# A recommendation tower: one table less in the last look-up unit, tables split in other pieces and another order

### What does this kernel compute?

```python
e = jnp.stack([tbl_0[ids[:, 0]], tbl_1[ids[:, 1]],
...
tbl_25[ids[:, 25]]], axis=1)                       # 512 x 26 x 128
combined = jnp.concatenate([e, r_dense_x[:, None, :]], axis=1)   # 512 x 27 x 128
interact = jnp.einsum('bfd,bgd->bfg', combined, combined)
z = interact[:, _TRIU_I, _TRIU_J]                  # 351 pairs, np.triu_indices(27, k=1)
h = jnp.concatenate([z, r_dense_x], axis=1)        # 512 x 479
h = jnp.maximum(h @ W_top1 + b_top1, 0.0)          # 512
h = jnp.maximum(h @ W_top2 + b_top2, 0.0)          # 256
y = h @ W_top3                                     # 512 x 1
```

### What does the change do?

- Unit 5 looks up feature 0 alone; feature 2 is gathered for tiles 1 to 3, with 65 gathers in all in place of 62.
- The second half of the first table (4 of 8 chunks) is split into high and low parts too; its first half stays fp32.
- The subtraction that makes the low part is done in two halves, with one-hot rows between them.
- The ring of VectorE's one-hot rows has 6 buffers instead of 5.
- The id rows are laid out on the host once for each of the 128 partitions, instead of one row being read 128 times; the first load of them is issued before ScalarE waits for `ones`.
- Table 1 is loaded before the first table's second half, table 2 before the id rows of unit 1.
- Layer 2 of tile 1 is issued half before and half after the grams of tile 2; the second half of layer 2 of tile 2 comes after the last transposes of tile 3, which now end in groups of 3 and 1.

```diff
 UNITS = [((1, 8), 0), ((9, 10), 0), ((18, 19), 0), ((20, 22), 0), ((25,), 0),
-         ((0, 2), 1)]
+         ((0,), 1)]
 FRONT = sum(first == 0 for _, first in UNITS)
 
 CHUNKS = [8, 8, 8, 8, 8, 10]
@@ -36,9 +36,12 @@
 BY_ACT = 5
 BY_DVE = [[c for c in range(n) if c != BY_ACT] for n in CHUNKS]
 HOTS = [sum(len(cs) for cs in BY_DVE[:u]) for u in range(len(UNITS) + 1)]
-RAWS, TABLE_RING, RING_DVE = 3, 4, 5
+
+SPLITS = [1, 0] + list(range(2, TABLES))
+RAWS, TABLE_RING, RING_DVE = 3, 4, 6
 WARM_UP = 12
 
+HALF = CHUNKS[0] // 2 * 128
...
+            return whole[:, HALF:] if k == 0 else raw[(k - 1) % RAWS][:, 0:chunks_of[k] * DIM]
...
-                sizes = [4, 4, 4, 2, 1]
+                sizes = [4, 4, 4, 3, 1]
...
-            eng.dma_start(id_rows[u][:, :], bass.AP(onehot_ids.tensor, sum(size[:u]), [[0, P], [1, size[u]]])
-                          ).then_inc(id_rows_loaded[u], 16)
+            eng.dma_start(id_rows[u][:, :], onehot_ids[:, sum(size[:u]):sum(size[:u + 1])]).then_inc(id_rows_loaded[u], 16)
...
+                    sp.wait_ge(lo_ready, SPLITS.index(k - RAWS) + 1)
                 sp.dma_start(raw[(k - 1) % RAWS][:, 0:chunks_of[k] * DIM], rows).then_inc(table_loaded[k], 16)
 
+            first_rows = tables[LOOKED_UP[0]].rearrange("(p c) d -> p (c d)", c=chunks_of[0])
             sp.dma_start(ids_sb[:, :, :], ids_tiles).then_inc(ids_loaded, 16)
-            load_table(0)
+            sp.dma_start(whole[:, 0:HALF], first_rows[:, 0:HALF]).then_inc(table_loaded[0], 16)
             load_table(1)
+            sp.dma_start(whole[:, HALF:], first_rows[:, HALF:]).then_inc(rest_loaded, 16)
+            load_table(2)
             load_id_rows(sp, 1)
-            load_table(2)
             load_table(3)
             sp.dma_start(dense_t[:, :, :, :], dense).then_inc(dense_loaded, 16)
             for u in range(2, len(UNITS)):
...
-                        if k == 0 and c == 0:
-                            pe.wait_ge(table_loaded[0], 16)
-                        if k == 0 and c == CHUNKS[0] // 2:
-                            pe.wait_ge(rest_loaded, 16)
-                        if k > 0 and c == 0:
-                            pe.wait_ge(hi_ready, k)
-                            pe.wait_ge(lo_ready, k)
-                        if k == 0:
+                        if k == 0 and c < CHUNKS[0] // 2:
+                            if c == 0:
+                                pe.wait_ge(table_loaded[0], 16)
                             mm = pe.matmul(to, whole[:, c * DIM:(c + 1) * DIM], hot.bitcast(F32)[:, i * width:(i + 1) * width],
-                                           start=(c == 0), stop=(c == CHUNKS[u] - 1))
-                        else:
-                            j = (k - 1) % TABLE_RING
-                            pe.matmul(to, table_hi[j][:, c * DIM:(c + 1) * DIM], hot[:, i * width:(i + 1) * width],
-                                      start=(c == 0), stop=False)
-                            mm = pe.matmul(to, table_lo[j][:, c * DIM:(c + 1) * DIM], hot[:, i * width:(i + 1) * width],
-                                           start=False, stop=(c == CHUNKS[u] - 1))
+                                           start=(c == 0), stop=False)
+                            continue
+                        begin = 0 if k > 0 else CHUNKS[0] // 2
+                        if c == begin:
+                            pe.wait_ge(hi_ready, SPLITS.index(k) + 1)
+                            pe.wait_ge(lo_ready, SPLITS.index(k) + 1)
+                        cols = slice((c - begin) * DIM, (c - begin + 1) * DIM)
+                        pe.matmul(to, table_hi[(k - 1) % TABLE_RING][:, cols], hot[:, i * width:(i + 1) * width],
+                                  start=(c == 0), stop=False)
+                        mm = pe.matmul(to, table_lo[(k - 1) % TABLE_RING][:, cols], hot[:, i * width:(i + 1) * width],
+                                       start=False, stop=(c == CHUNKS[u] - 1))
...
+            layer_2(1, 0)
 
             grams(2)
-            layer_2(1, 0)
...
             layer_2(2, 0)
+            turn_groups(3, range(4, GROUPS[3]))
             layer_2(2, 1)
-            turn_groups(3, range(4, GROUPS[3]))
...
+            def mask_table(k):
+                n, source = SPLITS.index(k), table_rows(k)
+                dve.wait_ge(table_loaded[k] if k > 0 else rest_loaded, 16)
+                if n >= 2:
+
+                    dve.wait_ge(hi_ready, n - 1)
+                dve.tensor_scalar(upper[n % 2].bitcast(U32)[:, 0:source.shape[1]], source.bitcast(U32), HIGH_BITS, None,
+                                  ALU.bitwise_and).then_inc(upper_ready, 1)
+
+            def rest_of_table(k, half):
+                n, source = SPLITS.index(k), table_rows(k)
+                width = source.shape[1] // 2
+                cols = slice(width * half, width * (half + 1))
+                dve.wait_ge(upper_ready, n + 1)
+                if k >= TABLE_RING:
+
+                    dve.wait_ge(hot_dve_used, HOTS[unit_of[k - TABLE_RING] + 1])
+                rest = dve.tensor_tensor(table_lo[(k - 1) % TABLE_RING][:, cols], source[:, cols], upper[n % 2][:, cols],
+                                         ALU.subtract)
+                if half == 1:
+                    rest.then_inc(lo_ready, 1)
+
             def split_table(k):
-                n, width = k - 1, chunks_of[k] * DIM
-                from_raw, up = raw[n % RAWS], upper[n % 2]
-                dve.wait_ge(table_loaded[k], 16)
-                if n >= 2:
-
-                    dve.wait_ge(hi_ready, n - 1)
-                dve.tensor_scalar(up.bitcast(U32)[:, 0:width], from_raw.bitcast(U32)[:, 0:width], HIGH_BITS, None,
-                                  ALU.bitwise_and).then_inc(upper_ready, 1)
-                dve.wait_ge(upper_ready, n + 1)
-                if n >= TABLE_RING:
-
-                    dve.wait_ge(hot_dve_used, HOTS[unit_of[k - TABLE_RING] + 1])
-                dve.tensor_tensor(table_lo[n % TABLE_RING][:, 0:width], from_raw[:, 0:width], up[:, 0:width],
-                                  ALU.subtract).then_inc(lo_ready, 1)
+                mask_table(k)
+                rest_of_table(k, 0)
+                rest_of_table(k, 1)
+
+            def unit_and_tables(u, a, b):
+
+                make_hot(u, range(0, 2))
+                mask_table(a)
+                rest_of_table(a, 0)
+                make_hot(u, range(2, 3))
+                rest_of_table(a, 1)
+                make_hot(u, range(3, 5))
+                mask_table(b)
+                rest_of_table(b, 0)
+                make_hot(u, range(5, 6))
+                rest_of_table(b, 1)
+                make_hot(u, range(6, 7))
...
             make_hot(0, range(0, 4))
             split_table(1)
+            split_table(0)
             make_hot(0, range(4, 7))
             split_table(2)
             split_table(3)
-            make_hot(1, range(0, 4))
-            split_table(4)
-            make_hot(1, range(4, 7))
-            split_table(5)
-            make_hot(2, range(0, 4))
-            split_table(6)
-            make_hot(2, range(4, 7))
-            split_table(7)
-            make_hot(3, range(0, 4))
-            split_table(8)
+            unit_and_tables(1, 4, 5)
+            unit_and_tables(2, 6, 7)
+            make_hot(3, range(0, 2))
+            mask_table(8)
+            rest_of_table(8, 0)
+            make_hot(3, range(2, 4))
+            rest_of_table(8, 1)
             make_hot(3, range(4, 7))
-            make_hot(4, range(0, 4))
-            split_table(9)
+            make_hot(4, range(0, 2))
+            mask_table(9)
+            rest_of_table(9, 0)
+            make_hot(4, range(2, 4))
+            rest_of_table(9, 1)
             make_hot(4, range(4, 7))
-            split_table(10)
...
+            move_h2(1)
 
             move_gram(dve, copy, gram_dve, 2, (0, 1))
-            move_h2(1)
...
+            load_id_rows(act, 0)
             act.wait_ge(ones_ready, 1)
-            load_id_rows(act, 0)
             act.activation(touched[:, :], ones[:, 0:1], ACT.Abs)
 
             act.wait_ge(minus_ready, len(row_id))
             make_hot(0)
             copy_upper(1)
+            copy_upper(0)
...
-            move_groups(act, copy, xt_act, 3, range(3, 4))
+            move_groups(act, copy, xt_act, 3, range(3, GROUPS[3]))
             move_h2(2)
-            move_groups(act, copy, xt_act, 3, range(4, GROUPS[3]))
...
-        "onehot_ids": np.concatenate(id_rows),
+        "onehot_ids": np.broadcast_to(np.concatenate(id_rows), (P, sum(len(r) for r in id_rows))),
```

More of the change, by code:

```diff
@@ L90, in dlrm_tower @@
         raw = [sb(f"raw{i}", [P, in_ring(RAWS, i)]) for i in range(RAWS)]
-        upper = [sb(f"upper{i}", [P, in_ring(2, i)]) for i in range(2)]
+        upper = [sb(f"upper{i}", [P, max(chunks_of[k] for k in SPLITS[i::2]) * DIM]) for i in range(2)]
         table_hi = [sb(f"table_hi{i}", [P, in_ring(TABLE_RING, i)], F32R) for i in range(TABLE_RING)]
```

(64 more changed lines are left out.)

### Where does the old version spend its time?

One profiled execution on the slowest core, in us unless ns is written; L12 is line 12 of the kernel. 1 busy time (PEld: TensorE's weight loads), 2 busy tenths in 40 slices (PEclk: granted clock), 3 DMA queues, 4 the chain that ended last, 5 costly groups with the idle time before them and its releaser, 6 DMA issues.

```text
span 111.1 us, 2529 instructions
## 1 busy us (share of the span) xinstructions
PE 102.9 (93%) x1034; PEld 87.5 (79%) x1034; DVE 72.2 (65%) x136; ACT 55.9 (50%) x100; POOL 66.7 (60%) x69
## 2 busy tenths in 40 slices
PE   5978999999999899999999999999799999899892
PEld 5943657888678568689998899989699897868970
DVE  5489999999999987999952356332265422085211
ACT  4083076993995775979704353451263523272021
POOL 2788777877877877777777777776777300000000
PEclk9999999999999999999999999999999999999999
DMA  1799999999785411111211111211121100000000
GB/s 46 196 416 385 371 339 340 242 356 341 267 280 164 175 50 47 47 32 47 62 55 55 47 53 55 63 47 53 47 71 53 47 0 0 6 0 6 0 0 1
DMA packets 6121, 13.51 MB, mean 122 GB/s; under 512 B 1919, under 2 KB 2687, under 8 KB 6110
## 3 DMA queue, kind: packets, MB, share of 16 engines
q1 hardware_dynamic: 3982, 9.03, 24.3%
q0 software_dynamic: 1984, 4.07, 12.0%
q10 hardware_dynamic: 144, 0.26, 1.1%
HBM read 13.35 MB, written 0.00 MB: 120 GB/s over the span
## 4 chain that ended last, share of the span: by engine, by line
PE 55%; DVE 20%; issue 11%; DMA 6%; ACT 5%; SPq 1%; DVEq 0%; ACTq 0%
PE bank_a L340 14%; DVE hot_dve L508 12%; PE bank_m L381 10%; PE bank_m L392 6%; DMA raw<-in_table 6%; DVE upper L518 5%; PE bank_m L301 4%; PE bank_m L303 4%; PE bank_a L349 4%; PE bank_t L320 3%; PE bank_m L373 3%; PE bank_t L400 2%; PE bank_a L301 1%; PE bank_a L358 1%; DVE table_lo L524 1%
## 5 line engine op out<-in xcount | busy, mean ns | idle before, releaser
L258 POOL DMA_INDIRECT x<-in_table,ids_sb x62 | 66.0, 1065 | 20.0 <-issue 18.3
L508 DVE TENSOR_SCALAR hot_dve<-id_rows,row_id 128x1024 fp32r<-128x1024 int16 (+2 forms) x44 | 27.6, 683 | 3.1 <-DMA id_rows<-in_onehot_ids 1.8
L301 PE MATMUL bank_a<-hot_dve,table_hi 128*128 128x512 f32 x49 | 20.9, 427 | 1.0 <-DVE hot_dve L508 0.5
L303 PE MATMUL bank_a<-hot_dve,table_lo 128*128 128x512 f32 x49 | 19.1, 391 | 0.0
L340 PE MATMUL bank_a<-xt 128*64 128x54 f32 x512 | 15.8, 223 | 1.3 <-issue 0.7
L340 PEld LDWEIGHTS bank_a<-xt 128*64 128x64 f32 x512 | 15.3, 138 | 2.0 <-issue 1.0
L498 DVE COPY gram<-bank_a 32x216 f32<-32x216 f32 (+1 forms) x24 | 10.7, 448 | 8.3 <-PE bank_a L340 7.9
L644 ACT CAST table_hi<-upper 128x1024 fp32r<-128x1024 f32 (+1 forms) x10 | 10.9, 1091 | 6.0 <-DVE upper L518 5.8
L623 ACT COPY gram<-bank_a 32x216 f32<-32x216 f32 (+1 forms) x24 | 9.4, 391 | 8.3 <-PE bank_a L340 7.6
L301 PEld LDWEIGHTS bank_a<-hot_dve,table_hi 128*128 128x128 f32 x49 | 9.2, 188 | 5.0 <-issue 2.0
L524 DVE TENSOR_TENSOR table_lo<-raw,upper 128x1024 fp32r<-128x1024 f32 (+1 forms) x10 | 12.8, 1279 | 0.3
(11 more groups left out here) (50 smaller groups left out, 113.7 us busy)
## 6 DMA issues: line engine op xcount, KB each, us to landing
raw<-in_table SPq DMA_DIRECT2D x8, 512.0 KB, 7.3
raw<-in_table SPq DMA_DIRECT2D x2, 640.0 KB, 4.0
x<-in_table,ids_sb POOLq DMA_INDIRECT x62, 2.8
id_rows<-in_onehot_ids SPq DMA_DIRECT2D x3, 256.0 KB, 9.7
w1p_sb<-in_w_pairs SPq DMA_DIRECT2D x1, 756.0 KB
whole<-in_table SPq DMA_DIRECT2D x2, 256.0 KB, 5.4
w_sb<-in_w SPq DMA_DIRECT2D x1, 512.0 KB
id_rows<-in_onehot_ids ACTq DMA_DIRECT2D x1, 256.0 KB, 4.8
```

Source lines behind the costliest of these rows:

```text
L258: pool.indirect_dma_start(x[t % 2][:, s - min(K_OF[t % 2::2]), :], None, tables[f][:, :], bass.IndirectOffsetOnAxis(ap=ids_sb[:, t, f:f + ...
L301: pe.matmul(to, table_hi[j][:, c * DIM:(c + 1) * DIM], hot[:, i * width:(i + 1) * width], start=(c == 0), stop=False)
L303: mm = pe.matmul(to, table_lo[j][:, c * DIM:(c + 1) * DIM], hot[:, i * width:(i + 1) * width], start=False, stop=(c == CHUNKS[u] - 1))
L508: dve.tensor_scalar(hot_dve[n % RING_DVE][:, 0:width], id_rows[u][:, :], row_id[CHUNKS[u]][:, c:c + 1], None, ALU.is_equal).then_inc(hot_d ...
```

### How long did it take before?

| | before |
|---|---|
| median of 3 runs | 112.67 us (112.59 to 112.96) |
| profiled execution, its own time | 112.9 us |
| its span | 111.1 us |
| TensorE matmul, busy | 102.9 us (93%) |
| VectorE, busy | 72.2 us (65%) |
| ScalarE, busy | 55.9 us (50%) |
| GpSimd, busy | 66.7 us (60%) |
| granted TensorE clock | 1.00 |
| gathers | 62 |
| DMA, mean | 122 GB/s |

### What did the forecast say?

The prediction took the gathers to bound the end: 65th issued near 90.2 us, landed at 92.7 to 93.0, last grams near 94.0 instead of 94.92, then about 16 us as before; 0.9 us gained, 111.7 us, range 110.8 to 112.5.

### What happened to the run time?

New time over old: 0.9632, so faster.

| | before | after |
|---|---|---|
| median | 112.79 us (112.59 to 112.96, 4 runs) | 108.64 us (108.47 to 108.96, 4 runs) |
| ratio | 1 | 0.9632 [0.9611, 0.9653] |
| span of the profiled execution | 111.1 us | 106.8 us |
| TensorE / VectorE busy | 102.9 / 72.2 us | 99.8 / 70.4 us |
| gathers, last one issued at | 62, 86.49 us | 65, 86.81 us |

The account below looks back on a forecast made before the run.

Parts of the forecast that it names:

- The matmuls that go: In unit 5 of the look-up, one of two tables goes: some 20 of 40 matmul records, 3.5 us of TensorE's path.
- The wait for the gathers: At the end, three more gathers at 1.25 us put the last issue near 90.2; most of the 3.5 us becomes waiting.
- The halves booked only as a cost: On VectorE ahead of TensorE's gapless stretch, half subtractions were to cost perhaps 0.5 us.
- a way to come out slower: Several more gathers slow to 1.6 us, the last lands at 95, then 113.3 us; slower by over 0.3% had 0.05.
- a small hope: Gathers between 45 and 55 us, slowed while VectorE is full, might get faster: perhaps a little more than 0.9 us gained.
- The front taken as even: On VectorE, about 1 us for splitting half a table and perhaps 0.5 for halves, about offset by ring and loads.
- TensorE's own limit: By TensorE alone, without waiting for the added gathers, the last tile's grams would start near 91.5 us instead of 94.92.
- Layer 2 around the grams: Second layer moved around the grams removes waits of 0.66 us before the last grams and 0.57 us before tile 2's.

### Why was the prediction wrong?

The forecast was 111.7 us; measured were 108.64 us, against 112.79 us before. "The exchange" below is feature 2 gathered instead of looked up; "halves" are subtractions of VectorE cut in two.

The main cause of the 4.15 us is the lost table, 3.46 us of matmuls, together with a stream of gathers that the half subtractions keep short enough to let it through; 1.19 us more come from an earlier front. The last grams were to start 0.92 us earlier than before, and they started 4.30 us earlier, 1.19 us in front of the grams of tile 0 and 3.11 us behind them. The traces show it so (us):

| kernel | grams of tile 0 start | from there to the last grams |
|---|---|---|
| before | 48.66 | 46.26 |
| before, half subtractions alone | 49.01 | 46.27 |
| before, one table exchanged for gathers alone | 48.38 | 44.70 |
| before, halves and exchange | 49.41 | 43.41 |
| after, exchange undone, ring of 5 | 47.97 | 45.22 |
| after, halves without one-hot rows between | 48.13 | 43.13 |
| after, subtractions whole (its slowest execution) | 53.01 | 43.12 |
| after | 47.47 | 43.15 |

Behind the front the exchange alone brings 1.56 us, with the halves 2.85 us, and the complete change 3.11 us. In execution time the exchange alone gave 1.5% (111.00 us, ratio 0.9851), all the rest of the change without it 1.2% (111.02 us, ratio 0.9877), and about 1% came only with both. With whole subtractions in the complete change the ratio is 0.9997: nothing of the gain is left.

- **The matmuls that go: right.** The prediction took 3.5 us off TensorE for the second table of the last look-up unit. Measured, the unit went from 7.16 to 3.70 us.
- **The wait for the gathers: the mechanism right, the size wrong, and this was the largest miss.** The prediction put the last of 65 gathers at 90.2 us by adding three gathers of 1.25 us to the old end at 86.49, and so let most of the 3.5 us turn into waiting. The last was issued at 86.81, and TensorE waits 0.51 us for a landing near the end. The old stream held about 3 us of stalls that the change itself removes: a gather that starts during a subtraction of 1.22 us ends only 0.82 us after it, and half subtractions of 0.69 us leave almost no such wait. With the halves alone put on the kernel before, the last of 62 gathers went from 86.49 to 83.30.
- **The halves booked only as a cost: wrong.** The forecast charged them 0.5 us on VectorE. It named stalled gathers as a way to come out slower, and for the gathers between 45 and 55 us as a small hope, but tied neither to the length of the subtractions. With the subtractions whole again and all else kept, the kernel took 113.05 us, ratio 0.9997; with halves one after the other it took 109.40 us, 0.9704. In the slowest execution with whole ones TensorE stood 6.0 us at the first transposes, the clock then fell to 1.2 GHz, and the last gather came at 92.21.
- **The front taken as even: wrong by 1.2 us.** The prediction let the costs of splitting half a table and of the half subtractions (about 1.5 us) cancel against the earlier loads and the deeper ring. The grams of tile 0 started 1.19 us earlier. VectorE's first one-hot rows start at 4.05 us instead of 5.90, and with nothing between the halves these grams start at 48.13 instead of 47.47.
- **TensorE's own limit: the sum doesn't come out.** The prediction let the last grams start near 91.5 us by TensorE alone. Its own terms (94.92 less 3.5, less the waits of 0.66 and 0.57, plus 0.3 for transposes) give 90.5. The forecast didn't rest on it, as the gathers were to end at 94.0. Measured were 90.62, with the front 1.19 us earlier and 0.51 us of waiting, so with an even front and no waiting it would be near 91.3: the figure of 91.5 was close by luck.
- **Layer 2 around the grams: about as forecast, until the gathers bind.** The waits of 0.57 and 0.66 us before the grams of tiles 2 and 3 are filled with half a layer each (0.99 and 0.89 us). No run isolates it. With all of the change but the exchange the stretch behind the front is 1.04 us shorter (45.22 against 46.26), which points to this step. On top of halves and exchange only 0.26 us came (43.41 to 43.15), as TensorE then meets the 0.51 us wait for a gather.

The halves weigh more in the complete change than in the old kernel. The likely reason is that TensorE now comes to the first transposes at 14.8 us instead of 18.1, while the first gather starts at 3.8 instead of 2.8: the front has become as tight on gathers as the end. How much of the 6.0 us is the stalled stream is only partly known. The eighth gather started 2.11 us later than with halves, and its landing took some 3.6 us longer, for a reason that no run shows.

Open stays how the front's part divides among the split of the first table, the order of the loads, the layout of the id rows and the ring of 6. Halves and exchange alone on the old kernel took 110.63 us (0.9798), so these parts with the order of layer 2 and the interleaving make up the 1.7% to 0.9632, of which interleaving is 0.7%; the others weren't run one by one.

### What carries over to other kernels?

When a change adds work to a stream that runs beside the critical engine, take its cadence apart before adding to it: a stream of 0.94 us gathers with some of 1.56 us is being stalled by something, and if the change touches that something the old end is no base for the new. Where GpSimd issues indirect DMAs beside VectorE, cut long two-input VectorE instructions into pieces, but only where something waits for the gathers. Alone it cost 0.4% here (ratio 1.0044). On the old kernel with the table exchanged it was worth 0.5%, and in the complete change, where TensorE waits for gathers at the front too, 2.9%.

### What did the runs show of the hardware?

- A gather that starts during a VectorE subtraction of two SBUF tiles ends 0.82 us after it: 17.63 after 16.81, 22.15 after 21.33, 19.41 after 18.59. In the kernel before it was 0.81 or 0.82 us in all eight subtractions of 1.22 us. One that starts just before isn't held up: that of 14.40 took 1.02 us with a subtraction from 14.64.
- Cutting such an instruction in two costs VectorE 0.07 us (1.22 against 1.29 us for the pair).
- The landing of a gather varies much while the tables load: with whole subtractions the eighth one took 7.46 us, in the complete change at most 3.84 us, and late landings in the chains of four kernels took 2.46 to 2.59 us.
- Standing still costs TensorE its clock. In the profiled execution with whole subtractions it was busy for 1.18 of the 5 us from 15 us on, and the granted clock then read 0.50 for the stretch of 20 to 25 us; its matmuls there took 0.43 us in the chain, 0.23 us at full clock. All ten executions of this kernel had a mean clock of 0.954 to 0.985.
